# Parting two streams of expert tiles at the start of an expert

**Profiler page.** The page is one execution under the profiler, slowest core; times in us unless marked ns, Lnnn a source line. Parts: engine busy times, 40 slices in busy tenths (PEclk is TensorE's granted clock), DMA queues, the critical chain, the costliest instruction groups (busy, mean ns, idle before and its releaser), DMA issues.

```text
span 2665.3 us, 35570 instructions; the slowest of 8 cores (2603.5 to 2665.3 us)
## 1 busy us (share of the span) xinstructions
PE 2130.5 (80%) x11962; PEld 1020.4 (38%) x11962; DVE 1119.2 (42%) x1992; ACT 970.9 (36%) x1611; POOL 552.1 (21%) x557
## 2 busy tenths in 40 slices
PE   2779999999999994999789674865665765797794
PEld 1334444444444442444334332332232332343342
DVE  4558888888888881223352110111111111121121
ACT  2657878777787871001102111211111111121121
POOL 0101212222121211000012121322120321232230
PEclk9889999999999996999899887887887887898897
DMA  7699999999999999978687999599999699857957
GB/s 189 162 117 127 131 131 130 131 128 132 131 129 129 131 131 196 165 114 228 211 180 162 206 191 206 118 235 187 207 196 206 117 225 188 178 126 138 196 112 150
DMA packets 109727, 431.02 MB, mean 162 GB/s; under 512 B 32288, under 2 KB 49056, under 8 KB 89696
## 3 DMA queue, kind: packets, MB, share of 16 engines
q0 software_dynamic: 91136, 363.50, 81.7%
q1 hardware_dynamic: 18416, 65.25, 7.8%
HBM read 1015.83 MB, written 155.78 MB: 440 GB/s over the span
## 4 chain that ended last, share of the span: by engine, by line
PE 51%; DMA 31%; another core or an unknown queue 6%; DVE 4%; issue 3%; ACT 2%; SPq 1%; POOL 1%; DVEq 0%; ACTq 0%; POOLq 0%
PE pq L427 17%; PE pq L1372 12%; DMA PD<-wdn,g_wrb 11%; DMA wt<-w1p 8%; DMA PG<-wc,g_wrb 7%; PE pS L1435 4%; PE pY L1435 4%; PE pS L1079 4%; PE pq L1079 4%; DMA out<-yb,idxS 2%; DMA PD<-wc 1%; DMA xf<-xin 1%; PE pT L1397 1%; DMA ynb<-yn_scr 1%
## 5 line engine op out<-in xcount | busy, mean ns | idle before, releaser
L427 PE MATMUL pq<-xln,wt 128*128 128x512 bf16 x3184 | 722.3, 380 | 11.4 <-DMA wt<-w1p 5.7
L1372 PE MATMUL pq<-PG,xTm 128*128 128x512 bf16 x2256 | 541.2, 388 | 64.7 <-DMA PG<-wgb,g_wrb 44.4
L1435 PE MATMUL pS<-PD,hTm 128*128 128x512 bf16 x660 | 215.3, 411 | 299.2 <-DMA PD<-wdn,g_wrb 292.3
L427 PEld LDWEIGHTS pq<-xln,wt 128*128 128x128 bf16 x3184 | 300.7, 98 | 359.9 <-issue 35.2
L1531 DVE COPY hTm<-pT 128x256 bf16<-128x256 bf16 x165 | 48.2, 292 | 763.4 <-PE pT L1383 762.9
L1372 PEld LDWEIGHTS pq<-PG,xTm 128*128 128x128 bf16 x2256 | 216.5, 100 | 301.5 <-issue 88.6
L816 DVE SCALAR_TENSOR_TENSOR acc<-raw,cw,acc 128x1024 f32<-128x1024 bf16 x192 | 303.3, 1580 | 21.8 <-ACT acc L639 8.1
L1515 ACT ACTIVATE yb<-pS,wsel 128x1024 f32<-128x1024 f32 x47 | 52.5, 1116 | 530.7 <-PE pS L1435 501.8
L375 POOL TENSOR_TENSOR accq<-accq,g 128x1024 f32<-128x1024 f32 x32 | 99.7, 3116 | 646.1 <-PE pq L427 494.2
L1311 POOL DMA_INDIRECT out<-yb,g_rt x47 | 75.5, 1606 | 761.4 <-DVE yb L1542 316.6
L1435 PE MATMUL pY<-PD,hTm 128*128 128x512 bf16 x660 | 212.8, 406 | 0.0
(11 more groups left out here) (220 smaller groups left out, 2473.5 us busy)
## 6 DMA issues: line engine op xcount, KB each, us to landing
wc<-wga POOLq DMA_DIRECT2D x128, 512.0 KB, 43.9
wt<-w1p POOLq DMA_DIRECT2D x66, 512.0 KB, 36.0
xf<-xin SPq DMA_DIRECT2D x16, 1024.0 KB, 5.9
wc<-wsx POOLq DMA_DIRECT2D x18, 512.0 KB, 48.9
g_xln2f<-w2t POOLq DMA_DIRECT2D x8, 1024.0 KB, 36.4
xres<-xin SPq DMA_DIRECT2D x32, 256.0 KB, 7.4
w2b<-w2t POOLq DMA_DIRECT2D x8, 1024.0 KB, 25.8
out<-x2sb SPq DMA_DIRECT2D x8, 1024.0 KB, 7.3
```

The lines of the kernel that those rows point to most:

```text
L427: mm = tensor.matmul(pq[q % 2][0:m, 0:b - a], w[:, kc, 0:m], xln[:, kc, a:b], start=(kc == 0), stop=(kc == KC - 1))
L1372: mm = tensor.matmul(pgu[(3 * i + j) % 2][:, :], src[:, kc, :], PG[P][:, j, 512 * kc:512 * kc + 512], start=(kc == 0), stop=(kc == KC - 1))
L1435: mm = tensor.matmul(pd[db // 2][:, (db % 2) * 512:(db % 2) * 512 + 512], hT[i % 2][:, kc, :], PD[P][:, kc, db * 512:db * 512 + 512], star ...
```

**Old kernel.**

- median of 3 runs: 2687.64 us (2686.54 to 2858.87)
- profiled execution, its own time: 2667.12 us
- span of the slowest core (core 1): 2665.3 us
- spans of cores 0 to 7: 2650.4, 2665.3, 2619.4, 2603.5, 2657.0, 2616.5, 2630.0, 2609.7 us
- granted TensorE clock, mean, cores 0 to 7: 0.904 to 0.910
- TensorE busy, core 1: 2130.5 us (80%)
- idle of TensorE before `down` (L1435): 299.2 us, most of it until DMA PD<-wdn
- idle of TensorE before `gate` (L1372): 64.7 us, most of it until DMA PG<-wgb

**Task.**

```python
x = x + mixer(layernorm(x))
x = x + moe(layernorm(x))

def moe(x):                                   # E, I, H = 16, 768, 2048
    scores = sigmoid(x @ router_w.T)
    _, topk_idx = top_k(scores + e_bias, 4)
    topk_w = take_along_axis(scores, topk_idx, axis=1)
    combine = zeros.at[token, topk_idx].add(topk_w / topk_w.sum(-1))
    for e in range(16):
        g, u = split(x @ gate_up_proj[e].T, 2)
        acc += combine[:, e, None] * (silu(g) * u @ down_proj[e].T)
    return acc + silu(x @ shared_gate_w.T) * (x @ shared_up_w.T) @ shared_down_w.T
```

**Change tried.** After `cex` and `cin` are computed, the new code takes `cut[0]`, the largest first tile of an expert that is at most 24. Where the tiles from there to the last are at most 23, it adds `24 - cut[0]` to the first tile of that expert and of all behind it, so that the second stream begins with this expert. The tiles from `cut[0]` to 23 hold no tokens then, and `gap` marks them in `same`, so that they fetch no weights. Where an expert begins at tile 24 already, the shift is zero. The number of tiles that are computed stays 47.

```diff
+    cut = small("cut", [128, 4], F32, 32)
+    gap = small("gap", [128, 24], F32, 96)
...
+            m = s_v.up(vector.scalar_tensor_tensor(n16[:, :], cex[:, :], 24.0, cex[:, :],
+                                                   op0=ALU.is_le, op1=ALU.mult))
+            vector.wait_ge(s_v.h, m)
+            s_v.up(vector.tensor_reduce(cut[:, 0:1], n16[:, :], axis=AX, op=ALU.max))
+            m = s_v.up(vector.tensor_scalar(cut[:, 1:2], cin[:, 15:16], -23.0, None, op0=ALU.add))
+            vector.wait_ge(s_v.h, m)
+            s_v.up(vector.tensor_tensor(cut[:, 1:2], cut[:, 1:2], cut[:, 0:1], op=ALU.is_le))
+            m = s_v.up(vector.tensor_scalar(cut[:, 2:3], cut[:, 0:1], -1.0, 24.0,
+                                            op0=ALU.mult, op1=ALU.add))
+            vector.wait_ge(s_v.h, m)
+            m = s_v.up(vector.tensor_mul(cut[:, 2:3], cut[:, 2:3], cut[:, 1:2]))
+            vector.wait_ge(s_v.h, m)
+            s_v.up(vector.tensor_scalar(cut[:, 3:4], cut[:, 2:3], -1.0, 24.0,
+                                        op0=ALU.mult, op1=ALU.add))
+            m = s_v.up(vector.tensor_scalar(n16[:, :], cex[:, :], cut[:, 0:1], cut[:, 2:3],
+                                            op0=ALU.is_ge, op1=ALU.mult))
+            vector.wait_ge(s_v.h, m)
+            s_v.up(vector.tensor_scalar(gap[:, :], crt[:, 0:24], cut[:, 3:4], None, op0=ALU.is_ge))
+            m = s_v.up(vector.tensor_add(cex[:, :], cex[:, :], n16[:, :]))
+            vector.wait_ge(s_v.h, m)
+            m = s_v.up(vector.tensor_add(cin[:, :], cex[:, :], c16[:, :]))
+            vector.wait_ge(s_v.h, m)
...
-            m = s_v.up(vector.memset(same[:, 24:25], 0.0))
+            s_v.up(vector.memset(same[:, 24:25], 0.0))
+            m = s_v.up(vector.tensor_tensor(same[:, 0:24], same[:, 0:24], gap[:, :], op=ALU.max))
```

**Predicted.** The prediction took the slowest core to bound the kernel, cores differing mainly by how many experts they fetch. It summed 2687.6 - 35 + 3 = 2656 us, between 2640 and 2676, with 0.90 on within 2%.

**Outcome.** The edit saved 1.2% of the run time.

With the change the kernel takes 2652.2 us, median of 6 runs (2649.67 to 2720.42), against 2686.26 us before in the same comparison. The ratio is 0.9877, 95% interval 0.9862 to 0.9892: by the ratio 33 us less, clear of the noise and within 2%. Medians in this text are over all runs of a kernel, but ratios, compared spans of cores and what is called kept runs leave out the runs in which one half of the chip was held at a lower clock. The profiled execution took 2650.24 us.

The account below looks back on a forecast made before the run.

Parts of the forecast that it names:

- Which cores, and how many fetches: Expert stage: cores 0, 1 and 4 fetch one expert twice, 16 long `PD` waits against 15, and are the slowest.
- The price of a fetch, 47 us: Last tile of core 1: removing the second fetch saves 40.4 us of waiting and about 7 us of half-clock matmuls.
- The order of the fetches: Second stream on the three cores: fetches come a tile or two later; put at nothing, give or take 10 us.
- The rival named in the prediction: Expert stage: the shift separates fetches sharing a stall, four or five more stalls on core 1 or 4, near 2695 us; slower by over 2%: 0.02.
- The sum: Whole kernel: 2687.6 us before, less 35 us gain, plus 3 us of added instructions, gives 2656 us.
- The new limit: End of program: core 6, untouched, becomes the slowest at 2630 us, so the program gains 35 us, not 47.
- The added instructions, 3 us: Ordering of the second shared tile: some fifteen tiny dependent VectorE instructions on every core, an estimated 3 us.

**Why the prediction was right on the time, and where its steps were wrong.**

The main cause: on cores 0, 1 and 4 an expert lay across the border of the two streams, so these cores fetched 431.02 MB where the others fetched 421.60 MB, and they were the longest. The change takes that fetch away and also moves the fetches of the second stream against those of the first, so that fewer of them fall into neighbouring tiles. Each is worth about half. With the added instructions alone the 47 routed tiles of the three cores took 37 us longer than those of the other five; with the fetch left out but no tile moved 21 us; with the tiles moved but the fetch kept 21 us; with both 0 us, and -3 us when measured again. The times of the kernel go the same way: 0.993 of before (0.9903 to 0.9957) with the fetch left out, 0.9944 (0.9924 to 0.9963) with the tiles moved, 0.9877 (0.9862 to 0.9892) with both, though the second measurement of both gave only some 0.993, from two runs.

**Which cores, and how many fetches: right.** The prediction took the three cores with 16 long waits on the down weights for those with one fetch too many, and the five with 15 for untouched. The bytes say the same: 9.42 MB went from cores 0, 1 and 4 and none from the others. After the change the routed tiles take 1155 us on the three cores and on the five alike, where it was 1195 and 1154 us.

**The price of a fetch, 47 us: wrong by more than a factor of two.** It was put together from the 40.44 us that the chain of waits gives the last transfer of the down weights, and 7 us at half clock. A piece of the chain is the time from the issue of the transfer to its landing, not the idle time of TensorE. It was issued at 2600.19 us, and until 2623.3 us TensorE worked on the tile before and on the gate matmuls of its own tile. The row of TensorE itself on core 1 has the idle time in brackets:

```profile
2641.11 1.01 PE L1435 MATMUL pS<-PD,hTm 128*128 128x512 bf16 x2 [17.79 <-DMA PD<-wdn,g_wrb]
```

17.8 us of idle time, and the last tile as a whole took 35.7 us, where it took 15.9 us with the fetch gone: 20 us. The half clock behind the wait has the other 2 us and not 7: the `down` matmuls of this tile ran from 2641.11 to 2648.3 us, 7.2 us, and without the fetch took 5.3 us. With only this fetch left out, the routed tiles of the three cores took 21 us longer than those of the others, where it was 37 us with the fetch: 16 us. It is less than 20 since on core 4 the last fetch cost only some 12 us, a last tile of 28 us.

**The order of the fetches: put at nothing, and worth 16 to 20 us.** The prediction held that two fetches that coincide share one wait, so that moving them against each other is worth nothing. A pair, two fetches in neighbouring tiles, cost 56 us above the plain tiles, and two fetches apart 42 us. Where the three cores had 15 pairs together they have 11 now, and with the tiles moved but the fetch kept their routed tiles were 21 us longer than those of the others and no longer 37 us. With the second stream one tile later everywhere, 14 pairs more on the eight cores cost 178 us in sum, 13 us each, and the kernel was no faster than before (1.0001, 0.9963 to 1.0038). That pairs cost this much is measured; that the transfers are the reason is read from two stretches of core 1 before, a pair and then a single fetch, with a part of the pair between them (start and end, length, busy time of each engine with its instructions, TensorE clock, DMA share, GB/s):

```profile
1743.00:1838.00 95.00, 43.59 (x224) 20.23 (x223) 9.30 (x24) 10.76 (x20) 16.67 (x16) 0.76 1.01 199
...
1765.00:1785.00 20.00, 0.13 (x1) 0.14 (x2) 0.65 (x2) 0.68 (x2) 6.59 (x6) 0.57 0.96 178
...
2587.00:2641.00 54.00, 36.33 (x197) 17.52 (x195) 9.06 (x24) 8.30 (x16) 6.21 (x5) 0.88 1.01 217
```

In the pair the DMA engines are full for 95 us and move 95 x 199 = 18.9 MB, two experts. In the stretch of the single fetch TensorE works for 36 of 54 us; in that of the pair it has 44 us of work to set against 95 us of transfers. The mean granted clock is lower there too, 0.76 against 0.88, between the levels of 2.4 GHz and 1.2 GHz: in the 20 us from 1765 us, in which TensorE worked for 0.13 us, it was 0.57. That is a small part of the price: a matmul of the pair kept TensorE busy for 0.195 us on average and one of the single fetch for 0.184 us, which over the 224 matmuls makes 2 us. The Trainium skill (DMA: Bandwidth & Descriptors, Issuing engines are not separate DMA queues) says that DMAs run on the same 16 engines and interleave, whichever engine started them. The share of 1.01, with one fetch and with two, agrees with it: the second fetch had to share engines that the first already filled. The rival named in the prediction, that the shift breaks up fetches which share a wait and so makes the kernel slower, had the opposite sign: fetches that stand apart are the cheaper ones.

**The sum: right by two errors that cancel.** 47 us for one fetch stood against some 20 us for it and 16 to 20 us for the order of the others. On the three cores the prediction had 47 us less, and they came 40 to 44 us nearer to the others. That this sum comes near is luck.

**The new limit: wrong in the core, near in the amount by luck.** The prediction had core 6, which the change does not touch, as the slowest at 2630 us, and so took a gain of 35 us and not 47. In the five runs of the change that its ratio uses core 0 was the slowest three times and core 1 twice, two cores that the change does touch, and the slowest of the untouched five was 1 to 7 us behind. When it was measured again it was core 0 once and core 6 once. The span of a core is no fixed number: in the profile before, the expert matmuls began at 1278 to 1285 us, and in the profile after at 1291 to 1297 us, each core 7 to 17 us later, though nothing ahead of them was changed. Four of the five untouched cores, 22 to 32 us longer in the profile after, were 15 to 26 us later already at the end of the shared tiles. Core 0 shows what that does: its routed tiles took 1166 us, where they had taken 1193 us, but it left the shared tiles at 1465 us and not 1439 us, so that its span fell by 2 us only. The profiled execution before, 2667.12 us, was itself some 20 us under the median of before. The prediction was lucky to take a difference of spans from the median and not the spans themselves.

**The added instructions, 3 us: right.** They are 12 and not some fifteen; they cost TensorE 2.5 us in the trace, and alone they gave 1.0017 (1.0001 to 1.0032), 5 us.

What stays open: when the change was measured a second time it won 17 us only (2650.68 and 2648.62 us against a median of 2667.0 us), while its routed stage was as short as the first time. In that profile core 0 was the longest at 2649.1 us, and it had left the shared tiles at 1465 us, where cores 2 and 7 left at 1440 to 1442 us. A late start like this one may be what hides the gain when a core with it is the longest; what sets it was not tried. The kernel with the change took about 2652 and 2650 us in the two measurements, and the kernel before about 2686 and 2667 us, so the difference lies with the kernel before; why is not settled. The size of the gain of the whole program is therefore 17 to 33 us, and only the gain within the routed tiles is firm.

**What to carry to other kernels.**

Don't price a transfer by its piece in the chain of waits; take the idle time of the waiting engine, or better the distance between two like instructions with it and without it. When two streams of work prefetch through the same DMA engines, count not only the transfers but those that fall into neighbouring tiles: here moving them apart was worth about as much to the three cores as leaving one out, and delaying the second stream by one tile lost 14 of 17 us. And when a program ends with its slowest core, take the gain up to the next core only, and look at how much the spans wander by themselves.

**What the runs showed of the hardware that was not expected.**

The scatters of results can be slow to land, and GpSimd waits for them: on core 1 before it sat idle for 295 us in 12 waits until an earlier scatter had landed. In a pair it stood for 45 us before a scatter (first column start, in brackets the idle time). The profile names no releaser for this one; the kernel waits there for the result `yb` of its tile, which VectorE had finished at 1793.5 us, and for the scatter ahead to land. So some 26 of the 45 us are left to that scatter, which had been issued at 1766.60 us. The fetch of weights issued last ahead of that scatter, at 1748.41 us, landed at 1812.7 us. That the scatter waited behind it in the same queue is a reading of this order, and was not tried.

```profile
1748.41 0.99 POOL L1281 DMA_INDIRECT PG<-wgb,g_wrb  x1 [2.38 <-PE pq L1372]
1766.60 1.60 POOL L1311 DMA_INDIRECT out<-yb,g_rt  x1 [17.20 <-DMA out<-yb,g_rt]
...
1773.55 0.99 POOL L1281 DMA_INDIRECT PG<-wgb,g_wrb  x1 [0.27 <-issue]
1819.48 1.61 POOL L1311 DMA_INDIRECT out<-yb,g_rt  x1 [44.94 <-issue]
1821.36 1.03 POOL L1290 DMA_INDIRECT PD<-wdn,g_wrb  x1 [0.27 <-issue]
```

The fetch of the down weights of the tile after next is issued only behind that scatter. Whether an earlier issue would shorten a pair was not tried; with the DMA share at 1.01 through the pair there is little room for it.
